# A scan block's instruction order: the next block's first products of u and B ahead of the seventh step

### What does this kernel compute?

```python
xi, z = split(seq @ in_proj_w.T)                   # 8 tokens, 32 channels each
xc = silu(conv1d(xi) + conv1d_b)                   # causal, 4 taps
dt, Bm, Cm = split(xc @ x_proj_w.T, [1, 17])       # 1 + 16 + 16
dt = softplus(dt * dt_proj_w + dt_proj_b)
dA = exp(dt[..., None] * A)                        # 32 x 16 a token
dBx = dt[..., None] * Bm[:, :, None, :] * xc[..., None]
def step(h, inp):
    a, b, c = inp
    h = a * h + b
    return h, sum(h * c[:, None, :], axis=-1)
ym = (scan(step, ...) + D * xc) * silu(z)
out = ym @ out_proj_w.T
```

### What was edited?

Only orders change; no instruction is added, removed or resized. On TensorE the seventh tap of the convolution, the turn, xi, the dt products and the C columns each move ahead of the decay rates or sums that they stood behind; u's transposition, the B columns and one more part of `sum_23` move ahead of the rates of step 7. On ScalarE the copy of u moves ahead of the exponentials of step 7. On VectorE `inputs(S + 1, other, 0)` moves from behind step 7 to behind step 6. On GpSimd `dt_u` moves ahead of the products with C of step 4.

```diff
--- before.py
+++ after.py
@@ -723,48 +723,51 @@
                     other = 1 - par
                     decay_rates(S, par, 2)
                     if not last:
-                        conv(S + 1, 0, 6)
+                        conv(S + 1, 0, 7)
                     decay_rates(S, par, 3)
                     if not last:
-                        conv(S + 1, 6, 9)
+                        conv(S + 1, 7, 9)
                     if not first:
                         direct(S - 1, other, 1)
+                    if not last:
+                        turn(S + 1)
+                    if not first:
                         sum_4567(S - 1, other, 0, 1)
                     if not last:
-                        turn(S + 1)
+                        for n in range(2):
+                            xi_half(S + 1, n)
                     decay_rates(S, par, 4)
                     if not first:
                         sum_4567(S - 1, other, 1, 2)
                     if not last:
-                        for n in range(2):
-                            xi_half(S + 1, n)
                         for n in range(2):
                             z_pair(S + 1, n)
                     if not first:
                         sum_4567(S - 1, other, 2, 3)
-                    decay_rates(S, par, 5)
                     if not last:
                         for n in range(2):
                             dt_half(S + 1, other, n)
+                    decay_rates(S, par, 5)
                     if not first:
                         sum_4567(S - 1, other, 3, FOLDED)
+                    if not last:
+                        c_columns(S + 1, other)
                     decay_rates(S, par, 6)
-                    if not last:
-                        c_columns(S + 1, other)
                     if not first:
                         turn_y(S - 1, 0, not last)
                     direct(S, par, 0)
-                    sum_23(S, par, 0, 2)
-                    decay_rates(S, par, 7)
+                    sum_23(S, par, 0, 3)
                     if not last:
                         for n in range(2):
                             turn_u(S + 1, n)
                         b_columns(S + 1, other)
+                    decay_rates(S, par, 7)
+                    if not last:
                         decay_rates(S + 1, other, 1)
-                    sum_23(S, par, 2, 4)
+                    sum_23(S, par, 3, 5)
                     if not first:
                         turn_y(S - 1, 1, not last)
-                    sum_23(S, par, 4, FOLDED)
+                    sum_23(S, par, 5, FOLDED)
                     sum_1(S, par)
                     if not first:
                         out_project(S - 1, not last)
@@ -974,9 +977,9 @@
                         c_rows(S + 1, other)
                     if not first:
                         gated_rows(S - 1, 0)
+                    if not last:
+                        u_rows(S + 1, other)
                     decays(S, 7)
-                    if not last:
-                        u_rows(S + 1, other)
                     if not last:
                         decays(S + 1, 1)
                     if not first:
@@ -1219,12 +1222,13 @@
                             added(S, par, t)
                         if t < L - 2:
                             inputs(S, par, t + 1)
+                        elif t == L - 2 and not last:
+                            inputs(S + 1, other, 0)
                         if t == 1 and not first:
                             gate(S - 1, other, 0)
                         if t == 5 and not first:
                             gate(S - 1, other, 1)
                     if not last:
-                        inputs(S + 1, other, 0)
                         inputs(S + 1, other, 1)
                         dots(S + 1, other)
                 mblocks(dve, scan_block)
@@ -1340,10 +1344,10 @@
                 def scan_block(S, par, first, last):
                     direct(S, par)
                     for t in STEPS:
+                        if t == 4 and not last:
+                            dt_u(S + 1, 1 - par)
                         times_c(S, par, t, 0)
                         times_c(S, par, t, 1)
-                        if t == 4 and not last:
-                            dt_u(S + 1, 1 - par)
                         fold(S, par, t)
                 mblocks(pool, scan_block)
```

More of the change, by code:

```diff
@@ L748, in scan_block @@
                             dt_half(S + 1, other, n)
+                    decay_rates(S, par, 5)
                     if not first:
                         sum_4567(S - 1, other, 3, FOLDED)
-                    decay_rates(S, par, 6)
                     if not last:
                         c_columns(S + 1, other)
+                    decay_rates(S, par, 6)
                     if not first:
@@ L976, in scan_block @@
                         gated_rows(S - 1, 0)
-                    decays(S, 7)
                     if not last:
                         u_rows(S + 1, other)
+                    decays(S, 7)
                     if not last:
```

### What did one profiled run look like?

How to read it: one execution, slowest core, us unless ns; L and a number is a source line. 1 busy time by engine, 2 the same in 40 slices (tenths; PEclk the granted TensorE clock), 3 DMA queues, 4 the chain that set the end, 5 groups by cost and what they waited for, 6 DMA issues and landing times. The chain is left out here.

```text
span 6413.0 us, 110365 instructions
## 1 busy us (share of the span) xinstructions
PE 5871.5 (92%) x30544; PEld 2224.7 (35%) x30544; DVE 4732.2 (74%) x6592; ACT 3594.5 (56%) x4150; POOL 4863.4 (76%) x2377
## 2 busy tenths in 40 slices
PE   8999998787899999878789999987979999998787
PEld 2222222455322222245532222224543222222454
DVE  6777773787777777378777777737877777772886
ACT  4666665454566666545456666654544666665453
POOL 2888885788188888579818888857982888885787
PEclk8999999898799999989889999998988999999898
DMA  0000000000000000000000000000000000000000
GB/s 30 1 0 0 0 0 1 1 0 0 27 0 0 0 0 0 1 1 0 0 27 0 0 0 0 0 1 1 0 6 22 0 0 0 0 0 1 1 0 13
DMA packets 7125, 21.94 MB, mean 3 GB/s; under 512 B 2592, under 2 KB 2720, under 8 KB 6816
## 3 DMA queue, kind: packets, MB, share of 16 engines
q1 hardware_dynamic: 6944, 19.62, 0.9%
HBM read 10.96 MB, written 8.39 MB: 3 GB/s over the span
## 5 line engine op out<-in xcount | busy, mean ns | idle before, releaser
L1056 DVE TENSOR_REDUCE arena<-ps 128x1 f32<-128x512 f32 x4096 | 2650.3, 687 | 651.5 <-PE ps L398 647.7
L835 ACT ACTIVATE arena<-ps 128x1024 f32<-128x1024 f32 x2048 | 2092.9, 1024 | 1447.2 <-PE ps L408 1414.7
L1288 POOL TENSOR_TENSOR arena<-arena 128x1024 f32<-128x1024 f32 x640 | 1507.4, 2355 | 592.5 <-ACT arena L835 357.0
L398 PE MATMUL ps<-arena 96*128 (+1 forms) x4096 | 1529.7, 396 | 30.0 <-DVEq L1075 17.3
L1292 POOL TENSOR_TENSOR arena<-arena 128x1024 f32<-128x1024 f32 x640 | 1509.3, 2358 | 50.1
L423 PE MATMUL ps<-arena 128*32 128x512 f32 x8192 | 1493.5, 606 | 31.0 <-POOL arena L1292 30.6
L426 PE MATMUL ps<-arena,cst 128*32 128x512 f32 x2816 | 1475.8, 607 | 0.0
L408 PE MATMUL ps<-arena 98*128 (+1 forms) x4096 | 1232.6, 383 | 1.9 <-ACT arena L835 1.4
L1330 POOL TENSOR_TENSOR arena<-arena 128x1024 f32<-128x1024 f32 x448 | 847.5, 1913 | 196.0 <-DVE ps L1182 191.5
L398 PEld LDWEIGHTS ps<-arena 96*128 (+1 forms) x4096 | 396.1, 97 | 1582.3 <-DVE arena L1056 632.2
L936 ACT ACTIVATE ps<-ps 128x1024 f32<-128x1024 f32 x448 | 431.2, 1006 | 661.5 <-PE ps L637 661.2
(11 more groups left out here) (122 smaller groups left out, 5013.4 us busy)
## 6 DMA issues: line engine op xcount, KB each, us to landing
x<-x_in SPq DMA_DIRECT2D x16, 512.0 KB, 7.6
out<-arena SPq DMA_DIRECT2D x16, 512.0 KB, 7.2
arena<-arena SPq DMA_DIRECT2D x256, 1.0 KB
cst<-consts_in SPq DMA_DIRECT2D x1, 2320.5 KB, 9.0
arena<-raw_in SPq DMA_DIRECT2D x1, 192.0 KB, 9.0
```

The source lines that it names most:

```text
L398: nc.tensor.matmul(ps[:, bank, :], qst[0:96, ds(j * TC + m // NCH * 128, 128)], kst[0:96, ds(head + m % NCH * TC, TC)], start=True, stop=T ...
L835: nc.scalar.activation(p32[:, u % NB, :], src, ACT.Exp, scale=SCALE).then_inc(s_p32, 1)
L1056: nc.vector.tensor_reduce(mx[:, m:m + 1], ps[:, bank, :], AX.X, ALU.max).then_inc(s_red, 1)
L1288: nc.gpsimd.tensor_tensor(acc[:, g % ACCS, :], p32[:, u % NB, :], p32[:, (u + 1) % NB, :], ALU.add).then_inc(s_pair, 1)
```

### What were the times without the change?

| what | value |
|---|---|
| time, median of 3 (lowest, highest) | 6413.46 us (6413.21, 6417.11) |
| the profiled execution: its time, its span | 6414.83 us, 6413.0 us |
| TensorE busy over the span | 5871.5 us, 92% |
| VectorE busy | 4732.2 us, 74% |
| ScalarE busy | 3594.5 us, 56% |
| GpSimd busy | 4863.4 us, 76% |
| six scan stretches, 5940.25 to 6265.00: length in all, mean | 324.75 us, 54.1 us |
| the same: mean busy of TensorE, VectorE, ScalarE, GpSimd | 45.70, 47.68, 27.11, 46.40 us |
| the same: granted TensorE clock, lowest and highest of a stretch | 0.77, 1.00 |

### What was predicted before the run?

The prediction took VectorE to pace the scan, with 28 of 32 blocks able to change. Per block, -3.3 + 0.7 + 1.8 = -0.8 us, times 28 is -22 us: 6391 us, range 6335 to 6440.

### What happened to the run time?

Change in run time: +0.91%.

| | before | changed |
|---|---|---|
| time, median of four | 6413.34 us | 6473.28 us |
| lowest, highest | 6411.82, 6417.11 us | 6467.25, 6475.96 us |
| ratio, 95% interval | | 1.0091 (1.0074 to 1.0109) |
| span of the profiled execution | 6413.0 us | 6470.0 us |

The change costs 60 us, 0.9%. 60 / 28 is 2.1 us for each block that has a next one.

A forecast was written before the change was run, and what follows sets the result against it.

The forecast's parts named there:

- The bound: In the scan VectorE sets the pace, busy 47.7 of 54.1 us; its idle is waits at block ends and for exponentials.
- The gain: At step 7, the next block's first product covers the exponential: at most 3.3 us a block saved, 0.7 us waiting back.
- The cost: On TensorE, xi ahead of the fourth rates and dt ahead of the fifth give back 1 to 2 us a block.
- the term of 1.8 us: Amount per block entered in the sum for xi and dt standing in front of rates on TensorE.
- the forecast sum of -0.8: Predicted net change per block in us: -3.3 + 0.7 + 1.8, over 28 blocks -22 us.
- The clock could shift the sum: TensorE's idle shrinks ahead of the convolution, grows ahead of the next first rates; a full-clock block is about 2 us shorter.
- The strongest way to the other side: xi and dt delay exponentials by 3.9 us, u comes later: 0.6 to 1 us a block lost, 6435 us; slower had 0.28.

### Why was the prediction wrong?

The main cause of the slowdown is that two groups of the next block's matmuls, xi and dt, were put in front of decay rates in TensorE's order, and this delayed the exponential of step 5. In the changed kernel with both put back, and all else kept, the time was 6386.53 us instead of 6473.28, below the 6415.11 us of the kernel before; the two moves alone, made in the kernel before, took it from 6415.11 to 6526.76 us.

- *The bound: VectorE paces the scan, and its idle is waits for exponentials and at block ends.* Right. VectorE's busy time hardly changed, and the changes in its idle (+60 us) account for the longer span (+57.0 us).
- *The gain: the first product covers step 7's exponential, 3.3 us a block, less 0.7 us of waiting for u and B.* Right, in sign and in size. Idle ahead of step 7 fell from 85.9 to 9.7 us, idle ahead of the products rose by 4.5 us: -71.7 / 28 = -2.6 us a block, as forecast.
- *The cost: xi and dt in front of rates give back 1 to 2 us a block.* This is the step that failed: the term of 1.8 us was too small, and no other stood for waits ahead of steps 1 to 6. Idle ahead of steps 1 to 6 rose from 85.7 to 220.7 us, 135.0 / 28 = 4.8 us a block. With xi and dt put back it was 136.3 us, so these two make 84.4 / 28 = 3.0 us of it; the time says the same, 86.8 / 28 = 3.1. The other 1.8 us a block comes from the rest of the new order, for which the forecast had no term. With 4.8 in place of 1.8 the forecast sum of -0.8 becomes +2.2 us a block, and 2.1 was measured.
- *Why the term was too small.* It was set at about half of what the moved matmuls take on TensorE, 1.95 and 1.98 us, without a row for that half. It missed what xi's move does to the work behind it. z is written to the PSUM banks that hold xi, so it waits for ScalarE's Silu, which reads xi there, and that stands behind the exponential of step 4 and a table load of 1.28 us. So the Silu starts 2.11 us after step 4's multiplication in both kernels (6182.50 and 6184.61 before, 6231.93 and 6234.04 after), however early xi is. The forecast did say that ScalarE's order there is unchanged and the chain gains little, but drew nothing from it for z. Finishing xi early only moved TensorE's idle time to just ahead of z: 2.95 us instead of 1.07. In one such block the granted clock was 1.00 while xi and the rates of step 4 ran (6227.8 to 6230.7) and 0.50 while z ran behind the gap, and the eight z matmuls took 2.4 to 3.8 us in 27 of the 28 blocks instead of 1.99. The Trainium skill, page "TensorE: Matmul & The Clock Gate", section "What's actually happening", says that a clock gate halves TensorE's rate depending on how busy it was recently; the trace agrees with the halving, 3.78 us against 1.99. In the changed kernel with the dt products alone put back, two blocks kept the full clock after the same gap, and their step 5 waited only 1.14 us, against 2.1 to 2.8 us in blocks whose z ran slowly: the clock is what xi's move costs there. The dt products cost by their place: with xi alone put back, step 5 waited 2.78 us, 1.64 us more than before.
- *The clock could shift the sum: less idle ahead of the convolution, more ahead of the next block's first rates.* Both happened. TensorE's idle ahead of the rates of step 2, behind which the convolution stands, went from 2.0 to 2.1 us in three of five blocks to 0.5 us or none, and the convolution's matmuls took 268.3 us in all instead of 291.9; ahead of the next block's first rates it idles 3.83 us, where it had 0.98 us or less in most blocks of the last image. The size given for the clock holds: between the starts of its product groups a block at the full clock took 51.6 us before, 1.8 us less than the mean of six. The place that mattered, ahead of z, was not named.
- *The strongest way to the other side: xi and dt delay the exponentials by their full 3.9 us, and 6435 us results.* The direction was right. Its 3.9 us is more than the 3.1 us a block that the two moves cost, and they did not cost it by their length alone, as part of it came through the clock. What it lacked is the 1.8 us of the rest of the new order.

What stays open is the cause of that other 1.8 us a block. Its place is known: with xi and dt put back, the waits ahead of step 2 are 27 us longer in all than before, those ahead of step 6 are 23 us and those ahead of step 1 are 8 us longer. The C columns stand directly in front of the rates of step 6, and the rates of step 2 stand behind the output projection, but neither place was tried by itself.

### What carries over to other kernels?

On an engine that runs in order, moving a chain forward helps only if its next link can start sooner; look first at what that link waits for on the other engine. If it can't, the move only shifts idle time to just ahead of the next dependent group, and on TensorE that group may then run at half the clock. What the moved work now stands in front of is charged with the group's new duration, not the one that it had in its old place.

### What did the runs show of the hardware?

A gap of the same length does not always have the same effect. In the changed kernel with dt put back alone, TensorE idled 2.96 us ahead of z and the eight matmuls took 1.99 us in one block; after 2.95 us they took 3.40 us in the next. With the two moves alone, made in the kernel before, z took 1.99 us in four of the 28 blocks after gaps of 2.95 us, and 2.4 to 3.8 us in the others. So the length of a gap alone does not tell the clock behind it.

In the changed kernel, the switch of ScalarE's tables between step 4's exponentials and the Silu took little more than the load itself: the exponentials end at 6232.73 (6230.80 + 1.93), the load of 1.28 us begins at 6232.75, and the Silu at 6234.04. The Trainium skill, page "ScalarE: Activation LUTs", section "What ACT_TABLE_LOAD costs", gives about 1283 ns for the load, which the trace bears out, and about 2.66 us in all with a drain; here 1.31 us passed in all, and the measurement decides.
